# Attention megakernel on one Trainium2 core: the MLP's first layer as plain float32 products, attended sums in two buffers, new orders of work

## The chip, the cores and the metric

The program runs on one core of one Trainium2 chip. The metric is the device time of one execution in microseconds (us). The kernel before was timed three times: median 1316.7 us, lowest 1314.85, highest 1319.64.

## What is computed

The input `x` holds 128 batches of 128 time steps of 128 features (8.4 MB), `adj` is one 128 x 128 matrix. Four blocks follow each other, each with a residual sum and a layer norm over the features. Cut to what matters here:

```
x = _layernorm(x + _L0_gnn_ref(...))   # two graph convolutions, then LSTMs over windows of 1 to 4 steps
x = _layernorm(x + _L1_gnn_ref(...))   # attention with 4 heads, masked by adj == 0
x = _layernorm(x + _L2_gnn_ref(...))   # aggregation, then a two-layer MLP with batch norms
x = _layernorm(x + _L3_gnn_ref(...))   # three masked graph products

# inside _L1_gnn_ref
scores = jnp.einsum('bhid,bhjd->bhij', q, k) / np.sqrt(HEAD_DIM) + mask
attn = jax.nn.softmax(scores, axis=-1)
out = jnp.einsum('bhij,bhjd->bhid', attn, v)

# inside _L2_gnn_ref
agg = jnp.einsum('nm,bmd->bnd', A_hat, features)
x = agg.reshape(-1, d)
h = jax.nn.relu(_batchnorm(x @ W1.T + b1, g1, be1))   # W1 is 256 x 128: the first layer
out = h @ W2.T + b2
```

The batch norm over all 16384 rows of `x @ W1.T` closes a stage: nothing of the second layer can start before the first layer is done for every batch.

## The kernel before

Features or time steps lie on the 128 partitions. The work is one program of three stages.

**Early stage** (up to about 671 us): graph convolutions and LSTMs, in 16 units of 8 batches over three lanes, with the order of each engine written out in tables (`PE_ORDER`, `ACT_ORDER`, ...). The change leaves it alone.

**Attention stage** (about 671 to 1038 us): 32 groups of 4 batches (`GROUPS`, `GB`). It holds the attention, the second layer norm, the aggregation and the MLP's first layer. Every engine runs a loop of "heads" (`groups`): in head H it goes through its list once, and an entry `(what, part, late)` works on group H - late. Heads 0 to 7 are unrolled, 8 to 31 are a hardware loop of two heads per turn, the rest is unrolled again. The lists set the order on each engine, and semaphores tie the engines together:

- PE (list `ATTENTION`): `turn` (transpose of the group, L1410), `keys` (L1414), `queries` (L1417), `values` (L1421), `mask` (bfloat16 products that fill the score banks with the mask, L1433), `scores` (L1442), `probT` 0 to 3 (transposes of the probabilities, one for each batch, L1448), `attend` 0 to 3 (L1456), `back` (transposes, L1463), `aggregate` (L1472) and `first` 0 and 1 (the two halves of the first layer, by `mm3`, L408 to L410).
- DVE: `max` and `sub` by halves of two batches (L1102, L1107), `sum` (L1116), `recip` (L1122), `add` (the attended sums times the reciprocals, into `y_f`, L1128), `stats` (layer norm statistics, L513), `agg_low` (L1141) and `stats_of` (batch norm statistics of the first layer, L1147).
- ACT: copies out of PSUM by `copy` (L795), `exp` (L883), the scaled queries (L875), `norm` (the layer norm into `x2_f`, L899).
- POOL: `copy` of the input (L728), `padd` (residual sum into `y_f`, L738), `rstd` (L499 to L518 and L745), and once `split_late_weights` (L754), which waits on ACT.

PSUM has 8 banks of 512 float32 columns: banks 0 to 3 hold the scores of a group, banks 4 to 7 are shared by the other products, by the table `HOME`. `bank_free` makes PE wait until the last user of a bank has been read.

`mm3` emulates a float32 product with three products of the faster format fp32r, over high and low parts of both operands. So the first layer needs each aggregate twice: ACT copies the high part out of PSUM ("aggregated"), and DVE subtracts it from the sum in PSUM for the low part ("agg_low"), after which the three products can start:

```python
pe.matmul(out, wt[0], mv[0], start=start, stop=False)
pe.matmul(out, wt[1], mv[0], start=False, stop=False)
return pe.matmul(out, wt[0], mv[1], start=False, stop=stop)
```

All other products of the stage but the mask are plain float32. The profile shows such a product as two records on PE.

There is one buffer `y_f` for the attended sums. `add` of a group (DVE) waits until `norm` of the group before (ACT) has read it (`wait_if(dve, x2_kept, g)`).

**Late stage** (from about 1038 us): the second layer, its batch norm, the last block. The change leaves it alone.

Of the kernel before, what the change touches and what calls it, by code (L numbers as in the profile page):

```python
# [176 lines left out]
def gnn_stack(nc, x_sbd, adj, adjT, Wg0, bg0, Wg1, bg1, WihT, WhhT, bih, bhh, Wqkv, W1T, b1, g1, be1,  # L177
# [53 lines left out]
    with ctx:  # L231
# [12 lines left out]
        def batch_sems(name):  # L244
# [96 lines left out]
        kept_r = Area(sb("kept_rounded", 4 * GC + 2 * 2 * P, F32R))  # L341
        w1_r = pair(kept_r, 2 * P)
        assert kept_r.whole.shape[1] + 14 * P <= (LANES - 1) * 4 * LC
# [4 lines left out]
        splits2 = [("w1", w1_r)]  # L348
# [6 lines left out]
        fm = Area(mid.enter_context(nc.sbuf_tensor("attention_scratch", [P, 18 * GC], F32)))  # L355
# [7 lines left out]
        y_f, x2_f = fm.take(GC), fm.take(GC)  # L363
# [185 lines left out]
        late_hi, late_lo = sem("late_hi"), sem("late_lo")  # L549
        agg_sums, agg_hi, agg_lo = sem("agg_sums"), sem("agg_hi"), sem("agg_lo")  # L550
# [123 lines left out]
        def _(pool):  # L674
# [43 lines left out]
            def do(what, part, g, place):  # L718
                if what == "copy":
# [14 lines left out]
                    if isinstance(g, int) and g == 3:  # L734
                        split_late_weights()
                if what == "padd":
                    pool.wait_ge(y_made, g + 1)
                    nc.gpsimd.tensor_tensor(y_f, y_f, xcols(g), ALU.add).then_inc(y_sums, 1)  # L738
# [12 lines left out]
            def split_late_weights():  # L751
                for n, (name, (hi, lo)) in enumerate(splits2):
                    pool.wait_ge(late_hi, n + 1)
                    nc.gpsimd.tensor_tensor(lo, raw2[name], f32(hi), ALU.subtract).then_inc(late_lo, 1)  # L754

            groups(pool, [("rstd", 0, 4), ("copy", 0, 0), ("padd", 0, 3)], do, pairs=4)
# [36 lines left out]
        def _(act):  # L793
# [63 lines left out]
            def do(what, part, g, place):  # L857
                if what == "turned":
# [5 lines left out]
                    if isinstance(g, int) and g == 3:  # L864
                        act.wait_ge(late_weights_in, 16 * LATE)
                        for name, (hi, _) in splits2:
                            copy(hi, raw2[name]).then_inc(late_hi, 1)
# [25 lines left out]
                if what == "norm":  # L893
# [4 lines left out]
                    for b in range(GB):  # L898
                        ins = nc.scalar.activation(x2_f[:, b * P:(b + 1) * P], y_f[:, b * P:(b + 1) * P], ACT.Identity,  # L899
                                                   bias=shift_cols[:, b:b + 1], scale=rstd[:, b:b + 1])  # L900
                    ins.then_inc(x2_kept, 1)
                if what == "aggregated":
# [3 lines left out]
                    copy(agg_r[place][0], home("aggregate")).then_inc(agg_hi, 1)  # L906
                if what == "first":
# [56 lines left out]
        def _(dve):  # L964
# [131 lines left out]
            def do(what, part, g, place):  # L1096
# [6 lines left out]
                if what == "sub":  # L1103
# [8 lines left out]
                    if isinstance(g, int) and g == 1 and part == 1:  # L1112
                        hat_scaled()
                if what == "sum":
# [8 lines left out]
                if what == "add":  # L1123
                    dve.wait_ge(inverted, g + 1)
                    dve.wait_ge(att_turned, g + 1)
                    wait_if(dve, x2_kept, g)
                    parts = [ap.rearrange("q (n d) -> q n d", d=DH) for ap in (y_f, home("back"))]
                    nc.vector.tensor_tensor(parts[0], parts[1], rden.unsqueeze(2).broadcast_to([P, GB * HEADS, DH]),  # L1128
                                            ALU.mult).then_inc(y_made, 1)
                if what == "stats":  # L1130
# [5 lines left out]
                    ln_sums(y_f, 0, GB).then_inc(att_work, 1)  # L1136
                if what == "agg_low":
# [440 lines left out]
```

## Time and profile before

| | |
|---|---|
| median of 3 runs | 1316.7 us (1314.85 to 1319.64) |
| time of the profiled execution | 1315.01 us |
| its span, first to last instruction | 1313.3 us |
| PE busy | 1239.9 us, 94% |
| DVE busy | 1029.2 us, 78% |
| ACT busy | 979.2 us, 75% |
| POOL busy | 324.9 us, 25% |
| mean granted clock of TensorE | 0.978 |

The time of the profiled execution is 1.7 us more than its span; the rest lies before the first and after the last instruction. "Busy" adds up the intervals in which an engine had work in flight. PE's products are pipelined, each is shown longer than the distance to the next, so on PE the distance from start to start says more than the duration. The granted clock is 1.00 where TensorE has its full clock (2.4 GHz) and 0.50 at the lower level (1.2 GHz).

### The profile page before, as it was taken

What the parts mean: (1) busy time and instruction counts of PE and PEld (TensorE: products, weight loads), DVE (VectorE), ACT (ScalarE), POOL (GpSimd) and SP (SyncE); (2) the same over time, 40 slices, a digit from 0 to 9 for tenths busy, and PEclk for the clock granted to TensorE, in tenths of its full rate; (3) what the DMA queues carried; (4) which work ended last, traced back from release to release, by engine and by line L of the source; (5) the groups of instructions that cost most, each with busy time, mean ns of one, the idle gap of its engine ahead of it and who ended that gap; (6) DMA issues with size and microseconds to landing.
All of it is one profiled execution on the core that took longest, in us unless ns stands there. A gap on an engine that the chain in (4) does not pass through costs nothing. (4 is left out here: it accounts for less than half of the span.)

```text
span 1313.3 us, 27129 instructions
## 1 busy us (share of the span) xinstructions
PE 1239.9 (94%) x9076; PEld 987.4 (75%) x9076; DVE 1029.2 (78%) x2412; ACT 979.2 (75%) x1905; POOL 324.9 (25%) x618
## 2 busy tenths in 40 slices
PE   7999999999999999998678999999999697999997
PEld 6799989989998998897656777777777333555553
DVE  3778777878787787777567999999999577778784
ACT  5876787687668768775357999999998584777776
POOL 0111121112112121211113443344443101232322
PEclk9999999999999999999898999999999797999999
DMA  3000100100010010001000000000000001222221
GB/s 129 1 1 17 33 1 1 33 17 1 17 33 1 1 33 16 1 1 35 1 1 18 26 25 24 24 31 25 24 24 25 32 0 26 72 87 85 91 80 57
DMA packets 19997, 37.80 MB, mean 29 GB/s; under 512 B 3408, under 2 KB 5328, under 8 KB 19792
## 3 DMA queue, kind: packets, MB, share of 16 engines
q1 hardware_dynamic: 19920, 36.80, 8.6%
q8 instruction: 46, 0.75, 0.3%
q14 instruction: 31, 0.25, 0.1%
HBM read 20.01 MB, written 16.78 MB: 28 GB/s over the span
## 5 line engine op out<-in xcount | busy, mean ns | idle before, releaser
L839 ACT ACTIVATE early_scratch<-banks,consts 128x256 f32<-128x256 f32 (+2 forms) x624 | 310.5, 566 | 107.2 <-PE banks L410 103.9
L408 PE MATMUL banks<-early_rounded 128*128 128x256 f32 (+2 forms) x1040 | 344.2, 331 | 20.3 <-DVE early_rounded L1040 17.5
L410 PE MATMUL banks<-early_rounded 128*128 128x256 f32 (+2 forms) x1040 | 339.2, 326 | 0.0
L409 PE MATMUL banks<-early_rounded 128*128 128x256 f32 (+2 forms) x1040 | 339.1, 326 | 0.0
L408 PEld LDWEIGHTS banks<-early_rounded 128*128 128x128 f32 x1040 | 198.1, 190 | 38.0 <-issue 13.5
L410 PEld LDWEIGHTS banks<-early_rounded 128*128 128x128 f32 x1040 | 197.9, 190 | 13.1
L695 POOL CAST early_rounded<-early_scratch 128x336 fp32r<-128x336 f32 (+2 forms) x160 | 92.3, 587 | 466.3 <-DVE early_scratch L1035 466.3
L409 PEld LDWEIGHTS banks<-early_rounded 128*128 128x128 f32 x1040 | 197.9, 190 | 12.0
L795 ACT ACTIVATE attention_scratch<-banks 128x512 f32<-128x512 f32 x256 | 139.1, 604 | 31.0 <-PE banks L1456 18.6
L846 ACT ACTIVATE early_scratch<-early_scratch 128x336 f32<-128x336 f32 (+2 forms) x176 | 87.7, 517 | 47.3 <-DVE early_scratch L1026 32.4
L1035 DVE TENSOR_TENSOR early_scratch<-early_scratch 128x336 f32<-128x336 f32 (+2 forms) x176 | 95.5, 553 | 31.6 <-ACT early_scratch L846 28.0
L1040 DVE TENSOR_TENSOR early_rounded<-early_scratch,early_rounded 128x336 fp32r<-128x336 f32 (+2 forms) x160 | 95.1, 600 | 30.1 <-POOL early_rounded L695 30.1
L1336 PEld LDWEIGHTS banks<-early_scratch 128*128 128x128 f32 x768 | 95.1, 195 | 3.7 <-POOL early_rounded L685 0.8
L1336 PE MATMUL banks<-early_scratch 128*128 128x128 f32 x768 | 96.3, 278 | 0.7 <-DMA early_scratch<-in_x_dram 0.5
L1515 PE MATMUL banks<-kept_scratch,late_scratch 128*128 128x384 f32 x256 | 90.5, 498 | 0.7 <-DVE late_scratch L1259 0.7
L774 POOL TENSOR_TENSOR late_scratch<-late_scratch,consts 128x8 f32<-128x8 f32 (+1 forms) x36 | 53.9, 1497 | 145.0 <-DVE late_scratch L1228 145.0
L1022 DVE TENSOR_TENSOR early_scratch<-early_scratch 128x256 f32<-128x256 f32 (+2 forms) x96 | 50.8, 529 | 49.0 <-ACT early_scratch L839 48.6
L1522 PE MATMUL banks<-late_scratch,kept_scratch 128*128 128x512 f32 x192 | 88.1, 595 | 0.6
L1515 PEld LDWEIGHTS banks<-kept_scratch,late_scratch 128*128 128x128 f32 x256 | 49.6, 194 | 42.4 <-issue 16.3
L518 POOL TENSOR_TENSOR consts<-consts 128x4 f32<-128x4 f32 (+1 forms) x48 | 60.3, 1256 | 79.8 <-DVE consts L492 77.3
L1116 DVE TENSOR_REDUCE attention_scratch<-attention_scratch 128x8 f32<-128x1024 f32 x64 | 77.0, 1205 | 0.5 <-ACT attention_scratch L883 0.5
L954 ACT ACTIVATE late_scratch<-late_scratch,consts 128x128 f32<-128x128 f32 x128 | 52.7, 483 | 31.9 <-POOL consts L780 31.9
(157 smaller groups left out, 2304.8 us busy)
## 6 DMA issues: line engine op xcount, KB each, us to landing
early_scratch<-in_x_dram SPq DMA_DIRECT2D x16, 512.0 KB, 3.6
x_away<-attention_scratch SPq DMA_DIRECT2D x32, 256.0 KB, 2.0
late_scratch<-x_away SPq DMA_DIRECT2D x32, 256.0 KB, 2.7
out_dram<-late_scratch SPq DMA_DIRECT2D x32, 256.0 KB, 2.0
x_all<-in_WihT_dram SPq DMA_DIRECT2D x1, 1024.0 KB, 8.4
x_all<-in_WhhT_dram SPq DMA_DIRECT2D x1, 768.0 KB, 9.9
wqkv<-in_Wqkv_dram SPq DMA_DIRECT2D x1, 192.0 KB, 7.0
kept_scratch<-in_W_dram SPq DMA_DIRECT2D x1, 192.0 KB, 2.4
```

The costliest lines, as they stand in the source:

```text
L408: pe.matmul(out, wt[0], mv[0], start=start, stop=False)
L409: pe.matmul(out, wt[1], mv[0], start=False, stop=False)
L410: return pe.matmul(out, wt[0], mv[1], start=False, stop=stop)
L695: nc.gpsimd.tensor_copy(view(dst[0]), view(src)).then_inc(states_hi[lane], 1)
L795: return nc.scalar.activation(dst, src, ACT.Copy)
L839: nc.scalar.activation(gate_f[lane][gate][:, 0:cols], bank(bank_set("lstm", n, unit), gate)[:, 0:cols], ACT.Tanh if gate == G else ACT.Sig ...
L846: nc.scalar.activation(gate_f[lane][G][:, 0:cols], cell_f[lane][:, 0:cols], ACT.Tanh)\
L1035: nc.vector.tensor_tensor(view(src), like_windows(gate_f[lane][O], step), like_windows(gate_f[lane][G], step), ALU.mult).then_inc(states[l ...
L1040: nc.vector.tensor_tensor(view(dst[1]), view(src), f32(view(dst[0])), ALU.subtract)\
L1336: ins = pe.matmul(out[:, b * P:(b + 1) * P], src[:, at:at + P], moving, start=n != 2, stop=n != 2 or b == LB // 2 - 1)
L1515: pe.matmul(banks[:, 2 + part, 0:3 * P], x3_f[place][:, part * P:(part + 1) * P], raw2["adjk"], start=True, stop=True).then_inc(mixed, 1)
L1522: ins = pe.matmul(by_batch(banks[:, 1, :], GB), raw2["w3"][:, k * P:(k + 1) * P], mixes[:, :, k, :], start=k == 0, stop=k == 2)
```

## The change

The first layer's products become one plain float32 product for each half, straight from `raw2["w1"]` and one float32 copy of the aggregate (`agg_f`). With that the low part of the aggregate (`agg_low` on DVE), the split of the weight (ACT and `split_late_weights` on POOL) and their semaphores go. `y_f` gets a second buffer, chosen by `place` (the group's parity), and `add` waits for the `norm` of two groups before. The lists of all four engines and the table `HOME` are new.

```diff
-        HOME = {("aggregate", 0): 7, ("attend", 0): 4, ("attend", 1): 4, ("attend", 2): 4, ("attend", 3): 4,
-                ("back", 0): 4, ("first", 0): 6, ("first", 1): 5, ("keys", 0): 6, ("probT", 0): 4, ("probT", 1): 4,
-                ("probT", 2): 6, ("probT", 3): 5, ("queries", 0): 7, ("turn", 0): 7, ("values", 0): 5}
+        HOME = {("aggregate", 0): 7, ("attend", 0): 7, ("attend", 1): 7, ("attend", 2): 7, ("attend", 3): 7,
+                ("back", 0): 7, ("first", 0): 5, ("first", 1): 6, ("keys", 0): 5, ("probT", 0): 5, ("probT", 1): 4,
+                ("probT", 2): 4, ("probT", 3): 6, ("queries", 0): 6, ("turn", 0): 4, ("values", 0): 4}
...
-        agg_r = [pair(kept_r, GC) for _ in range(2)]
+        agg_f = [aggregates.take(GC) for _ in range(2)]
...
-        y_f, x2_f = fm.take(GC), fm.take(GC)
+        y_f, x2_f = [fm.take(GC) for _ in range(2)], fm.take(GC)
...
-                    if isinstance(g, int) and g == 3:
-                        split_late_weights()
...
-            groups(pool, [("rstd", 0, 4), ("copy", 0, 0), ("padd", 0, 3)], do, pairs=4)
+            groups(pool, [("padd", 0, 4), ("rstd", 0, 4), ("copy", 0, 0)], do, pairs=4)
...
-                    copy(agg_r[place][0], home("aggregate")).then_inc(agg_hi, 1)
+                    copy(agg_f[place], home("aggregate")).then_inc(agg_kept, 1)
...
-            groups(act, [("keys", 0, 1), ("exp", 0, 2), ("queries", 0, 1), ("exp", 1, 2), ("probT", 0, 2),
-                          ("values", 0, 1), ("first", 0, 5), ("turned", 0, 0), ("probT", 1, 2), ("probT", 3, 2),
-                          ("probT", 2, 2), ("aggregated", 0, 4), ("att", 0, 2), ("first", 1, 5), ("norm", 0, 3)], do, pairs=4)
+            groups(act, [("probT", 2, 3), ("norm", 0, 4), ("att", 0, 3), ("first", 1, 6), ("keys", 0, 1),
+                          ("values", 0, 1), ("exp", 0, 2), ("queries", 0, 1), ("first", 0, 5), ("turned", 0, 0),
+                          ("exp", 1, 2), ("aggregated", 0, 4), ("probT", 1, 2), ("probT", 0, 2), ("probT", 3, 2)], do, pairs=4)
...
-                    wait_if(dve, x2_kept, g)
-                    parts = [ap.rearrange("q (n d) -> q n d", d=DH) for ap in (y_f, home("back"))]
+                    wait_if(dve, x2_kept, g - 1)
+                    parts = [ap.rearrange("q (n d) -> q n d", d=DH) for ap in (y_f[place], home("back"))]
...
-                    nc.vector.tensor_tensor(agg_r[place][1], home("aggregate"), f32(agg_r[place][0]), ALU.subtract)\
-                      .then_inc(agg_lo, 1)
...
-            groups(dve, [("add", 0, 2), ("stats_of", 0, 5), ("stats_of", 1, 5), ("sum", 0, 1), ("stats", 0, 2),
-                          ("sum", 1, 1), ("max", 0, 0), ("max", 1, 0), ("agg_low", 0, 3), ("recip", 0, 1),
-                          ("sub", 0, 0), ("sub", 1, 0)], do, pairs=4)
+            groups(dve, [("sum", 0, 1), ("sum", 1, 1), ("stats_of", 0, 8), ("max", 0, 0), ("recip", 0, 1),
+                          ("sub", 0, 0), ("max", 1, 0), ("add", 0, 1), ("sub", 1, 0), ("stats_of", 1, 8),
+                          ("stats", 0, 1)], do, pairs=4)
...
-            ATTENTION = [("aggregate", 0, 5), ("attend", 1, 3), ("attend", 0, 3), ("attend", 3, 3), ("attend", 2, 3),
-                         ("first", 1, 6), ("keys", 0, 1), ("queries", 0, 1), ("back", 0, 3), ("values", 0, 1),
-                         ("first", 0, 5), ("mask", 0, 1), ("probT", 0, 2), ("scores", 0, 1), ("turn", 0, 0),
-                         ("probT", 1, 2), ("probT", 3, 2), ("probT", 2, 2)]
+            ATTENTION = [("probT", 3, 3), ("scores", 0, 2), ("probT", 2, 3), ("attend", 0, 3), ("keys", 0, 1),
+                         ("attend", 1, 3), ("attend", 3, 3), ("attend", 2, 3), ("first", 1, 6), ("values", 0, 1),
+                         ("back", 0, 3), ("queries", 0, 1), ("first", 0, 5), ("turn", 0, 0), ("aggregate", 0, 4),
+                         ("probT", 0, 2), ("probT", 1, 2), ("mask", 0, 1)]
...
-                    pe.wait_ge(agg_lo, g + 1)
-                    mm3(pe, home(what, part), cut(w1_r, part * P, (part + 1) * P), agg_r[place])\
-                      .then_inc(w1_sums[part], 1)
+                    pe.wait_ge(agg_kept, g + 1)
+                    pe.matmul(home(what, part), raw2["w1"][:, part * P:(part + 1) * P], agg_f[place], start=True,
+                              stop=True).then_inc(w1_sums[part], 1)
```

Line numbers in the rows below are those of each version: what is L1410, L1414, L1417, L1421, L1433, L1442, L1448, L1456, L1463 and L1472 before is L1392, L1396, L1399, L1403, L1415, L1424, L1430, L1438, L1445 and L1454 after it, and the three products of `mm3` (L408 to L410) become one at L1459.

One head of PE in the steady part, from the attends on. Before, the four attends of a group (16 small products of 32 columns each) stand together:

```order
L1456 MATMUL banks<-attention_scratch 32x128 x16
L408 MATMUL banks<-kept_rounded 128x512
L409 MATMUL banks<-kept_rounded 128x512
L410 MATMUL banks<-kept_rounded 128x512
L1414 MATMUL banks<-attention_scratch,wqkv 128x512
L1417 MATMUL banks<-attention_scratch,wqkv 128x512
```

After it, from the scores on:

```order
L1424 MATMUL banks<-attention_scratch 128x128 x16
L1430 MATMUL banks<-consts,attention_scratch 128x128 x4
L1438 MATMUL banks<-attention_scratch 32x128 x4
L1396 MATMUL banks<-attention_scratch,wqkv 128x512
L1438 MATMUL banks<-attention_scratch 32x128 x12
L1459 MATMUL banks<-aggregates,kept_scratch 128x512
```

The keys now stand between the first attend and the other three, the first layer is one product, and the scores of a group have moved behind `probT` 3 of the group before.

The first heads on PE, before, from the values of group 0 on:

```order
L1421 MATMUL banks<-wqkv,attention_scratch 128x128 x4
L1433 MATMUL banks<-mask,ident_bf 32x512 x16
L1442 MATMUL banks<-attention_scratch 128x128 x16
L1410 MATMUL banks<-consts,attention_scratch 128x128 x4
L1414 MATMUL banks<-attention_scratch,wqkv 128x512
```

and after it, from the values of group 0 on:

```order
L1403 MATMUL banks<-wqkv,attention_scratch 128x128 x4
L1399 MATMUL banks<-attention_scratch,wqkv 128x512
L1392 MATMUL banks<-consts,attention_scratch 128x128 x4
L1415 MATMUL banks<-mask,ident_bf 32x512 x16
L1424 MATMUL banks<-attention_scratch 128x128 x16
```

The transpose of group 1 (L1392) now stands ahead of the mask and the scores of group 0.

## Rows read from the trace of the kernel before

**Rows 1.** Windows: us, busy us (x instructions) of PE, PEld, DVE, ACT, POOL, clock, DMA, GB/s
```profile
705.30:712.10 6.80, 6.61 (x70) 5.42 (x70) 5.96 (x10) 4.61 (x9) 4.32 (x11) 0.61 0.07 26
...
720.46:993.20 272.74, 272.74 (x3384) 211.02 (x3380) 262.73 (x388) 249.38 (x469) 113.00 (x286) 1.00 0.07 25
...
1026.90:1031.20 4.30, 3.85 (x12) 3.04 (x13) 1.36 (x3) 1.76 (x4) 0.00 (x0) 0.50 0.16 61
```

**Rows 2.** Timeline of PE, one steady head; columns: start us, us, then the instructions
```profile
838.68 1.08 PE L1456 MATMUL banks<-attention_scratch 128*32 128x128 f32 x32
839.70 0.50 PE L408 MATMUL banks<-kept_rounded 128*128 128x512 f32 x1
...
840.50 1.02 PE L1414 MATMUL banks<-attention_scratch,wqkv 128*128 128x512 f32 x2
841.35 1.02 PE L1417 MATMUL banks<-attention_scratch,wqkv 128*128 128x512 f32 x2
842.21 0.60 PE L1463 MATMUL banks<-consts,attention_scratch 128*128 128x128 f32 x4
842.65 1.06 PE L1421 MATMUL banks<-wqkv,attention_scratch 128*128 128x128 f32 x8
843.46 0.48 PE L408 MATMUL banks<-kept_rounded 128*128 128x512 f32 x1
843.78 0.40 PE L409 MATMUL banks<-kept_rounded 128*128 128x512 f32 x1
844.01 0.40 PE L410 MATMUL banks<-kept_rounded 128*128 128x512 f32 x1
844.34 0.43 PE L1433 MATMUL banks<-mask,ident_bf 32*32 32x512 bf16 x16
...
848.20 1.06 PE L1472 MATMUL banks<-kept_scratch,attention_scratch 128*128 128x128 f32 x8
849.18 1.08 PE L1456 MATMUL banks<-attention_scratch 128*32 128x128 f32 x32
```

**Rows 3.** Waits of all engines in 720 to 980 us: total us, times, longest
```profile
DVE attention_scratch L1128 <- ACT attention_scratch L899: 9.4, 25, 0.5
```

**Rows 4.** Groups of DVE in 720 to 980 us: busy us, mean ns, idle before
```profile
L1141 DVE TENSOR_TENSOR kept_rounded<-banks,kept_rounded 128x512 fp32r<-128x512 f32 x25 | 17.0, 681 | 0.3 <-ACT kept_rounded L795 0.3
```

**Rows 5.** Timeline of PE, a head with no first layer behind the attends
```profile
714.46 1.12 PE L1414 MATMUL banks<-attention_scratch,wqkv 128*128 128x512 f32 x2
715.42 1.02 PE L1417 MATMUL banks<-attention_scratch,wqkv 128*128 128x512 f32 x2
```

**Rows 6.** Timelines of the first heads: POOL, DVE and PE
```profile
677.99 0.52 PE L1410 MATMUL banks<-consts,attention_scratch 128*128 128x128 f32 x3 [0.53 <-POOL attention_scratch L728]
...
678.88 1.21 DVE L1102 TENSOR_REDUCE consts<-banks 128x8 f32<-128x1024 f32 x1
...
696.48 0.72 POOL L754 TENSOR_TENSOR kept_rounded<-kept_scratch,kept_rounded 128x256 fp32r<-128x256 f32 x1 [9.50 <-ACT kept_rounded L795]
...
698.57 0.88 DVE L513 BATCH_NORM_STATS2 consts<-attention_scratch 128x6 f32<-128x128 f32 x4 [4.39 <-POOL attention_scratch L738]
...
705.29 0.66 PE L1433 MATMUL banks<-mask,ident_bf 32*32 32x512 bf16 x16 [3.62 <-DVE attention_scratch L1107]
```

**Rows 7.** Timelines of DVE: the maxima of groups 5 and 31, and the end
```profile
732.35 1.22 DVE L1102 TENSOR_REDUCE consts<-banks 128x8 f32<-128x1024 f32 x1
...
1005.27 1.22 DVE L1102 TENSOR_REDUCE consts<-banks 128x8 f32<-128x1024 f32 x1
...
1019.36 0.69 DVE L1128 TENSOR_TENSOR attention_scratch<-banks,attention_scratch 128x512 f32<-128x512 f32 x1 [2.68 <-ACT attention_scratch L899]
...
1034.04 1.90 DVE L1158 BATCH_NORM_AGGREGATE consts<-kept_scratch 128x2 f32<-128x192 f32 x2
```

**Rows 8.** Timeline of ACT in one steady head
```profile
853.78 1.05 ACT L883 ACTIVATE attention_scratch<-attention_scratch 128x1024 f32<-128x1024 f32 x1
```

More of the change, by code:

```diff
@@ L338, in gnn_stack @@
         early.close()
-        kept_r = Area(sb("kept_rounded", 4 * GC + 2 * 2 * P, F32R))
-        w1_r = pair(kept_r, 2 * P)
-        assert kept_r.whole.shape[1] + 14 * P <= (LANES - 1) * 4 * LC
+        aggregates = Area(sb("aggregates", 2 * GC))
+        assert aggregates.whole.shape[1] + 14 * P <= (LANES - 1) * 4 * LC
         kept = Area(sb("kept_scratch", 14 * P + GROUPS * 18))
@@ L733, in do @@
                         prepare()
-                    if isinstance(g, int) and g == 3:
-                        split_late_weights()
                 if what == "padd":
                     pool.wait_ge(y_made, g + 1)
-                    nc.gpsimd.tensor_tensor(y_f, y_f, xcols(g), ALU.add).then_inc(y_sums, 1)
+                    nc.gpsimd.tensor_tensor(y_f[place], y_f[place], xcols(g), ALU.add).then_inc(y_sums, 1)
                 if what == "rstd":
@@ L749, in prepare @@
                   .then_inc(hat_pow, 1)
[L751 to L754, printed above, removed]
-            groups(pool, [("rstd", 0, 4), ("copy", 0, 0), ("padd", 0, 3)], do, pairs=4)
+            groups(pool, [("padd", 0, 4), ("rstd", 0, 4), ("copy", 0, 0)], do, pairs=4)
             pool.wait_ge(bn_var, 1)
@@ L863, in do @@
                     copy(xT_f, home("turn")).then_inc(xT_kept, 1)
[L864 to L867, printed above, removed]
                 if what == "keys":
@@ L898, in do @@
                     for b in range(GB):
-                        ins = nc.scalar.activation(x2_f[:, b * P:(b + 1) * P], y_f[:, b * P:(b + 1) * P], ACT.Identity,
+                        ins = nc.scalar.activation(x2_f[:, b * P:(b + 1) * P], y_f[place][:, b * P:(b + 1) * P], ACT.Identity,
                                                    bias=shift_cols[:, b:b + 1], scale=rstd[:, b:b + 1])
@@ L1113, in do @@
                         hat_scaled()
+                    if isinstance(g, int) and g == 2 and part == 1:
+                        hat_made()
                 if what == "sum":
@@ L1135, in do @@
                     wait_if(dve, shift2, g)
-                    ln_sums(y_f, 0, GB).then_inc(att_work, 1)
-                if what == "agg_low":
-                    if isinstance(g, int) and g == 0:
-                        hat_made()
-                    dve.wait_ge(agg_hi, g + 1)
-                    nc.vector.tensor_tensor(agg_r[place][1], home("aggregate"), f32(agg_r[place][0]), ALU.subtract)\
-                      .then_inc(agg_lo, 1)
+                    ln_sums(y_f[place], 0, GB).then_inc(att_work, 1)
                 if what == "stats_of":
@@ L1377, in _ @@
             banks_free(len(ORDER))
-            ATTENTION = [("aggregate", 0, 5), ("attend", 1, 3), ("attend", 0, 3), ("attend", 3, 3), ("attend", 2, 3),
-                         ("first", 1, 6), ("keys", 0, 1), ("queries", 0, 1), ("back", 0, 3), ("values", 0, 1),
-                         ("first", 0, 5), ("mask", 0, 1), ("probT", 0, 2), ("scores", 0, 1), ("turn", 0, 0),
-                         ("probT", 1, 2), ("probT", 3, 2), ("probT", 2, 2)]
-            DRAINED = {"turn": [xT_kept], "keys": [k_kept], "aggregate": [agg_lo], "queries": [q_kept], "values": [v_kept],
+            ATTENTION = [("probT", 3, 3), ("scores", 0, 2), ("probT", 2, 3), ("attend", 0, 3), ("keys", 0, 1),
+                         ("attend", 1, 3), ("attend", 3, 3), ("attend", 2, 3), ("first", 1, 6), ("values", 0, 1),
+                         ("back", 0, 3), ("queries", 0, 1), ("first", 0, 5), ("turn", 0, 0), ("aggregate", 0, 4),
+                         ("probT", 0, 2), ("probT", 1, 2), ("mask", 0, 1)]
+            DRAINED = {"turn": [xT_kept], "keys": [k_kept], "aggregate": [agg_kept], "queries": [q_kept], "values": [v_kept],
                        "back": [y_made], "probT": probT_kept, "first": first_kept, "attend": [att_kept] * GB}
```

8 lines of the change are left out of this document (2 added, 6 removed).

## The prediction

> **What bounds the kernel now.** I read the windows first, to see which engine fills the attention stage, the only one the change touches; then the timeline of PE in one steady head, to see how the head's time is made up; then the waits and groups of DVE, the next engine; last the timelines of the first heads and of the end of the stage, where the pipeline fills and empties.
>
> In the windows, the stretch from the transpose of group 5 (720.46) to that of group 31 (993.2) holds 26 heads in 272.74 us, 10.49 us a head. PE is busy in all of it, DVE in 262.73 us (10.1 a head), ACT in 249.38 (9.6) [rows 1]. A busy share alone would not prove that PE is the bound, since its products overlap. The timeline does: one head goes from the attends at 838.68 to the next at 849.18, and each block of products starts when the one before has streamed its columns. Keys take 0.85 us from start to start for 512 columns, queries 0.86 [rows 2], and none of these rows has an idle time with a releaser behind it. DVE, in contrast, has one wait a head, about 0.38 us before "add", for ACT's norm (9.4 us in 25 times) [rows 3]; that norm itself stands on ACT behind copies that wait for PE. So PE sets the pace, and DVE follows 0.4 us behind.
>
> **The first layer on PE.** Before, values and the half "first 0" take 842.65 to 844.34, 1.69 us, and "first 1" behind the attends takes 839.70 to 840.50, 0.80 us; together 2.49 [rows 2]. Each is three fast products of 0.23 us (843.78 to 844.01). Now each half is a plain float32 product of 512 columns, as keys and queries are: 0.86 us. What lies around changes too. Behind attends the first full-size block is 0.10 longer: keys directly behind attends take 714.46 to 715.42, 0.96 us, where the queries after them take 0.86 [rows 5]. A change from full-size to small products costs as much: 0.33 us from the last fast product to the mask instead of 0.23 [rows 2]; it stays, ahead of the mask, in whatever block stands there. Values, 512 columns in 8 records, I take at 0.89, since the fast product behind them no longer overlaps them. New: 0.89 + 0.86 + 0.96 + 0.10 = 2.81, so **+0.32 us a head**. Bounds: +0.14 if only the bare blocks change (0.86 + 0.96 against 0.80 + 0.88), +0.42 if each plain product also pays 0.05 more of its own.
>
> **The lone attend on PE.** The new list puts keys between the first attend of a group and the other three. So PE enters and leaves the small shape once more a head. From rows: the aggregate ahead of the attends takes 848.20 to 849.18, 0.98 us, 0.09 over my 0.89 for the same columns; behind them a block is 0.10 longer [rows 5]; and the attends take 1.02 us (838.68 to 839.70), where 16 products of 128 columns, four side by side, would be as long as one of 512, 0.86: 0.16 for the start and end of the group [rows 2]. **+0.35 us a head.** Bounds: 0 if the neighbours hide it (never less, since no shape change goes), 0.45 if the exit costs more for a group of four. The Trainium skill says the same of the kind ("TensorEngine Tiling (Array Packing)", Key Properties: changing the tiling mode drains TensorE), and speaks against this part of the change; by the array's depth of 128 cycles, which "TensorE: Matmul & The Clock Gate" (Step-by-step) gives for a drain, an estimate is 0.053 us for each of two more changes at 2.4 GHz, 0.11 a head, and the sum below would be 6.2 us lower. The rows show about three times as much, so they decide.
>
> All other blocks of a head are the same products in another order. 10.49 + 0.32 + 0.35 = 11.16 us a head, and over 26 heads **+17.4 us**.
>
> **What DVE, ACT and POOL give.** "agg_low" goes: 0.68 us long, 0.6 from start to start, each head [rows 4]. DVE's need falls to about 9.5 us. At nothing: PE covers it, and DVE was not last; if PE did not cover it, it would be worth 0.6 a head. The second `y_f` takes away the 0.38 us wait of "add" [rows 3], on the same non-critical engine: nothing as well. What is late next for "add" is "back" of its own group, since the list now has it in the same head as "max" and "sub" of the next group. The queue behind it on DVE is "sub" 1, the batch norm statistics and "stats"; who waits is the mask on PE and the exponentials on ACT. Counting from the start of `probT` 3: back ends near 6.8, "sub" 1 near 8.8, the mask starts near 10.8. That covers it by 2 us. `norm` moves one head later and has the second buffer for that.
>
> **The first heads.** Before, POOL waited 9.50 us for ACT's high part of the weight at L754, with the residual sum of group 0 behind it, so DVE stood 4.39 us before "stats" of group 0 [rows 6]. L754 goes: -4.4. Against that the transpose of group 1 now stands ahead of the mask and scores of group 0; it starts at 677.99, waiting for POOL. 0.44 + 0.36 + 1.10 later, and 0.3 for the result to land, DVE can take the first maximum at 680.2 instead of 678.88 [rows 6]: +1.4. **-3.0 us.** Bounds: 0, if DVE finds another wait; -5.7, if the stall of 3.62 us before the mask at 705.29 also goes and with it the stretch of 6.8 us at a mean clock of 0.61 behind it [rows 1, 6], 2.7 us longer than at 1.00.
>
> **The end of the stage.** From the last maximum at 1005.27 to the closing of the statistics at 1034.04 are 28.8 us [rows 7], a chain through group 31. Its "add" waited 2.68 us for the norm of group 30. Two buffers end that wait, but ACT now copies the attended sums of group 31 behind that same norm, so most of it moves there. "Stats" of group 30 stands about 1.6 us nearer to the last maximum, and the last scores have no transpose ahead of them (0.4): **-2.0 us**, bounds +1.0 and -2.7 - 0.4. The last aggregate and products run at the lower clock before (0.50 from 1026.90 to 1031.20 [rows 1]), and will again; at that level a plain product costs 1.7 us, which the upper bound takes in.
>
> **The sum.** 17.4 - 3.0 - 2.0 = +12.4. The profiled execution took 1315.0 us, so 1327.4; the median of three runs is 1.7 above that execution, and I give 1328 us. A measurement of this kernel can tell about 0.3% (4 us) from no change.
>
> **Rivals.**
>
> 1. The saving of the fast products was small and the shape changes hide: +0.14 a head and a free lone attend give +3.6, the ends -5.0 or more: -1.4, and with half of the lone attend +3: 1314 to 1320. The change then doesn't show in the time. For it: the blocks of products overlap in the records. Against it: 0.98 and 0.96 are starts, not modelled ends. 15%.
>
> 2. The other side, faster: not PE but the loop "add", residual, statistics, norm, "add" over the single `y_f` sets the pace, and PE's 0.09 to 0.16 us around the small shapes are waits that follow from it. It decides from the point where PE's need is below 10.49 - 0.38. Then the second buffer and the lost "agg_low" would bring the head to about 10.1, and 26 x -0.4 - 5 = -15: 1301 us. For it: the wait of 0.38 comes every head. Against it: all gaps on PE are alike in each head and sit at shape changes, also in the first heads, where DVE is not near [rows 5]. 10%.
>
> 3. A new wait of PE: `probT` 3 stands between the mask and the scores, and needs the second exponentials of its group, which run on ACT (1.05 us [rows 8]) behind queries, "first" and the transposed input. By the count above they end about 0.4 us before PE comes. If ACT is 0.8 later, PE waits 0.4 a head with the scores behind it: +10.4 more, 1338 us. 13%.
>
> **Chances.** The forecast has the remaining 62%; its own range is 1321 to 1335. Faster by over 0.3%: rival 2, 0.10. Within 0.3%: rival 1, 0.15. Slower: the forecast and rival 3, 0.75. For 8 in 10 the range reaches down into rival 1, to 1318, and up towards rival 3, to 1337.
>
> **What would show it.** In the profile after: one product of the first layer lasts 0.86 us from start to start, 0.96 behind the attends; the lone attend adds about 0.35, seen as a block of 0.35 to 0.4 for four products and 0.96 for the keys behind it; a head takes 11.1 to 11.2 us, by the distance of the transposes; PE has no idle time with a releaser; DVE waits about 1.6 us a head, before "add" for the "back" products or before "max" for the scores; POOL has no 9.5 us wait. I am wrong if the head is at or below 10.5 us (then PE was not the bound), or above 11.4 with an idle time of PE before L1430.

## The result and the profile after

The changed kernel takes 1332.2 us (median of four runs, 1331.4 to 1333.5) against 1316.7 before (1314.9 to 1319.6): ratio 1.0118, interval 1.0103 to 1.0132. It is slower by 1.2%. The profiled execution took 1331.42 us, 16.4 more than that of before; that difference is what I account for here.

First the windows of the changed kernel: a stretch of the first heads, the steady stretch, the end of the stage (columns as in [rows 1]).

```profile
705.30:712.10 6.80, 6.80 (x107) 4.79 (x107) 5.78 (x10) 5.14 (x10) 3.03 (x10) 1.00 0.02 4
720.00:1005.00 285.00, 283.32 (x3243) 193.52 (x3242) 239.94 (x347) 245.56 (x457) 108.51 (x276) 1.00 0.06 24
1023.40:1050.40 27.00, 19.02 (x130) 10.40 (x130) 20.46 (x37) 16.92 (x33) 7.69 (x21) 0.94 0.08 30
```

In the steady stretch PE is busy for all but 1.7 of 285 us and DVE for 84% of it, where it was 96% [rows 1]. PE is still the bound, and by more. In the first window the granted clock is 1.00, where it was 0.61 before [rows 1]. Now PE's timeline over more than one head (start us, us, instructions). The lines moved: `turn` is L1392 now, `keys` L1396, `values` L1403, `mask` L1415, `scores` L1424, `probT` L1430, `attend` L1438, `aggregate` L1454, `first` L1459.

```profile
841.17 0.43 PE L1415 MATMUL banks<-mask,ident_bf 32*32 32x512 bf16 x16
841.53 0.66 PE L1430 MATMUL banks<-consts,attention_scratch 128*128 128x128 f32 x4
...
843.22 0.66 PE L1430 MATMUL banks<-consts,attention_scratch 128*128 128x128 f32 x4
843.81 0.43 PE L1438 MATMUL banks<-attention_scratch 128*32 128x128 f32 x8
844.16 1.12 PE L1396 MATMUL banks<-attention_scratch,wqkv 128*128 128x512 f32 x2
845.22 0.86 PE L1438 MATMUL banks<-attention_scratch 128*32 128x128 f32 x24
846.01 1.13 PE L1459 MATMUL banks<-aggregates,kept_scratch 128*128 128x512 f32 x2
846.98 1.05 PE L1403 MATMUL banks<-wqkv,attention_scratch 128*128 128x128 f32 x8
...
849.16 1.02 PE L1459 MATMUL banks<-aggregates,kept_scratch 128*128 128x512 f32 x2
850.02 0.60 PE L1392 MATMUL banks<-consts,attention_scratch 128*128 128x128 f32 x4
...
852.32 0.43 PE L1415 MATMUL banks<-mask,ident_bf 32*32 32x512 bf16 x16
852.90 0.54 PE L1430 MATMUL banks<-consts,attention_scratch 128*128 128x128 f32 x3
```

Three things are to be seen. A plain product of the first layer (L1459) takes 0.86 us from start to start, 0.97 behind the attends, where three fp32r products took 0.80 and 0.88 [rows 2]. The lone attend (L1438 x8) takes 0.35, and the keys behind it (L1396) 1.06 where they took 0.85 [rows 2]. And the mask (L1415) takes 0.36 at 841.17, as in [rows 2], but 0.58 at 852.32: 0.22 us in which nothing is waited for. That comes in every second head of the hardware loop, 11 times in all.

The maxima of groups 0, 5 and 31 and the closing of the statistics on DVE, the counterparts of [rows 6, 7]:

```profile
680.76 1.23 DVE L1088 TENSOR_REDUCE consts<-banks 128x8 f32<-128x1024 f32 x1 [1.21 <-PE banks L1424]
...
730.92 1.23 DVE L1088 TENSOR_REDUCE consts<-banks 128x8 f32<-128x1024 f32 x1 [0.73 <-PE banks L1424]
...
1023.38 1.21 DVE L1088 TENSOR_REDUCE consts<-banks 128x8 f32<-128x1024 f32 x1
...
1050.38 1.02 DVE L1140 BATCH_NORM_AGGREGATE consts<-kept_scratch 128x2 f32<-128x192 f32 x1
```

They cut the 16.4 us into three. The first heads: maximum 5 is at 730.92 for 732.35, -1.4. The 26 heads from there: 292.46 for 272.92, that is 11.25 for 10.50 us a head, +19.5. The end: 27.0 for 28.8, -1.8. Together +16.3. Of the first part, +0.6 lies ahead of the stage, in work that the change leaves alone: the first transposes of the stage start at 671.97 for 671.37, so from there to maximum 5 the kernel gained 2.0.

The waits of 727 to 1010 us (total, times, longest) show who follows whom:

```profile
ACT attention_scratch L785 <- PE banks L1430: 22.9, 25, 1.1
DVE attention_scratch L1116 <- issue: 21.2, 14, 1.6
DVE attention_scratch L1116 <- PE banks L1445: 18.5, 11, 1.7
```

DVE's "add" (L1116) now waits 1.6 us a head. In 11 of the 25 heads the row names "back" (L1445) on PE, in the other 14 nothing ("issue"); the norm of [rows 3] is named in none.

### The profile page after: what moved, and what is told of

It reads as the page before. It is cut to its first block, busy times and chain, and to the rows that moved or that the text cites. A ratio compares the mean times of both kernels' runs of the same rounds, so it can differ in the third digit from the quotient of the medians.

```text
span 1329.7 us, 26944 instructions
## 1 busy us (share of the span) xinstructions
PE 1262.2 (95%) x9012; PEld 972.9 (73%) x9012; DVE 1012.8 (76%) x2380; ACT 980.8 (74%) x1904; POOL 323.0 (24%) x617
## 4 chain that ended last, share of the span: by engine, by line
PE 85%; DVE 7%; ACT 4%; issue 2%; POOL 1%; DMA 1%; SPq 0%; ACTq 0%; DVEq 0%; POOLq 0%
PE banks L406 11%; PE banks L407 11%; PE banks L408 11%; PE banks L1495 6%; PE banks L1502 6%; PE banks L1318 6%; PE banks L1430 5%; PE banks L1471 5%; PE banks L1459 4%; PE banks L1438 3%; PE banks L1424 3%; PE banks L1396 3%; PE banks L1403 2%; PE banks L1454 2%; PE banks L1399 2%; ACT early_scratch L829 2%
## 5 line engine op out<-in xcount | busy, mean ns | idle before, releaser
L408 PE MATMUL banks<-early_rounded 128*128 128x256 f32 (+2 forms) x1040 | 339.6, 327 | 0.0
L408 PEld LDWEIGHTS banks<-early_rounded 128*128 128x128 f32 x1040 | 198.5, 191 | 13.2
L785 ACT ACTIVATE attention_scratch<-banks 128x512 f32<-128x512 f32 x256 | 142.3, 605 | 45.1 <-PE banks L1430 28.9
L1088 DVE TENSOR_REDUCE consts<-banks 128x8 f32<-128x1024 f32 x64 | 77.9, 1217 | 6.4 <-PE banks L1424 5.2
L733 POOL TENSOR_TENSOR attention_scratch<-attention_scratch,x_all 128x512 f32<-128x512 f32 x32 | 41.1, 1286 | 169.6 <-DVE attention_scratch L1116 169.6
L1430 PE MATMUL banks<-consts,attention_scratch 128*128 128x128 f32 x512 | 75.6, 280 | 4.6 <-ACT attention_scratch L869 2.1
```

The lines of the kernel that those rows point to most:

```text
L785: return nc.scalar.activation(dst, src, ACT.Copy)
L1430: ins = pe.transpose(home(what, part)[:, h * P:(h + 1) * P], heads_of(prob[part // 2])[:, h, part % 2, :], ident)
```

## The experiments

Each of the twelve was timed beside the kernel before, whose median was 1315.4 to 1316.6 us there; the ratios are against those. The last three columns are from one execution each. A head is the distance of the maxima of groups 5 and 31 over 26; the end runs from there to the closing of the statistics.

| run | us | ratio, interval | max 5 | head | end |
|---|---|---|---|---|---|
| kernel before | 1316.7 | | 732.35 | 10.50 | 28.8 |
| kernel after | 1332.2 | 1.0118 (1.0103 to 1.0132) | 730.92 | 11.25 | 27.0 |
| e1 | 1322.0 | 1.0047 (1.0033 to 1.0062) | 727.26 | 10.82 | 31.5 |
| e2 | 1323.7 | 1.0054 (1.0040 to 1.0069) | 731.52 | 10.92 | 27.2 |
| e3 | 1331.4 | 1.0115 (1.0099 to 1.0130) | 731.62 | 11.16 | 28.4 |
| e9 | 1349.2 | 1.0252 (1.0236 to 1.0268) | 734.13 | 11.68 | 30.2 |
| e4 | 1331.2 | 1.0111 (1.0094 to 1.0128) | 733.62 | 10.95 | 31.9 |
| e13 | 1327.3 | 1.0090 (1.0074 to 1.0106) | 734.51 | 10.93 | 28.6 |
| e11 | 1315.3 | 0.9996 (0.9987 to 1.0005) | 734.70 | 10.51 | 27.6 |
| e5 | 1314.7 | 0.9996 (0.9986 to 1.0005) | 731.47 | 10.49 | 28.2 |
| e6 | 1314.2 | 0.9983 (0.9973 to 0.9993) | 728.27 | 10.50 | 32.4 |
| e8 | 1322.3 | 1.0038 (1.0024 to 1.0051) | 734.00 | 10.58 | 32.5 |
| e10 | 1342.4 | 1.0200 (1.0183 to 1.0217) | 735.58 | 11.37 | 31.7 |
| e12 | 1311.6 | 0.9961 (0.9949 to 0.9973) | 728.30 | 10.49 | 29.4 |

**e1: the plain first layer alone,** in the orders, banks and single sum of before (the edit in short).

```diff
-   ("agg_low", 0, 3) on DVE, split_late_weights on ACT and POOL, mm3(...) for "first"
+   pe.matmul(out, raw2["w1"] half, agg_f[place]) for "first"
```

> The kernel before with only the first layer changed (plain float32 product, no low part of the aggregate, no split of the weight); lists, banks and the one y_f as before. Theory (PE sets the head's pace): a head of 10.49 + 0.32 = 10.81 us, 26 heads +8.3, the first heads -4.4 as POOL no longer waits at L754: 1320 to 1322 us. Rival (DVE's loop sets the pace): a head of 10.1 or less, 1302 us or less. Rival (the fast products saved nothing): a head of 10.49 to 10.6, 1312 to 1316.

A head is 0.33 us longer: the first term, alone. Its maximum 5 is 5.1 us earlier than before. 1.3 of that lies ahead of the stage (first transposes at 670.10 for 671.37); the rest came with the weight's split, which is gone here. The end is 2.7 longer, with the granted clock at 0.57 in four microseconds of it where it was 1.00 before. DVE waits 1.3 us a head there, 28.5 in 22 times before "add", by the rows for the norm.

**e2: the attends in one block,** in the kernel after.

```diff
- ("attend", 0, 3), ("keys", 0, 1), ("attend", 1, 3)
+ ("keys", 0, 1), ("attend", 0, 3), ("attend", 1, 3)
```

> The changed kernel with the first attend put behind the keys, so that the four attends stand together again; nothing else. Theory (one more visit to the small shape costs 0.35 us a head): the head falls from 11.25 to about 10.9, 26 to 31 heads give -9 to -11 us against the changed kernel, 1321 to 1323 us. Rival (the neighbours hide the visit): no change, 1331 to 1333.

8.5 us faster than after, just under the 9 to 11 expected, and 0.33 a head: the second term. PE's timeline shows where it lay:

```profile
851.52 0.66 PE L1430 MATMUL banks<-consts,attention_scratch 128*128 128x128 f32 x4
852.01 1.02 PE L1396 MATMUL banks<-attention_scratch,wqkv 128*128 128x512 f32 x2
852.97 1.08 PE L1438 MATMUL banks<-attention_scratch 128*32 128x128 f32 x32
853.98 1.12 PE L1459 MATMUL banks<-aggregates,kept_scratch 128*128 128x512 f32 x2
```

The transposes before the keys fall from 0.59 to 0.49, since they no longer end at a small shape; keys and the sixteen attends together take 1.97 for 2.20.

**e9: the lone attend alone,** in the kernel before.

```diff
- ("attend", 1, 3), ("attend", 0, 3), ("attend", 3, 3), ("attend", 2, 3), ("first", 1, 6), ("keys", 0, 1)
+ ("attend", 0, 3), ("keys", 0, 1), ("attend", 1, 3), ("attend", 3, 3), ("attend", 2, 3), ("first", 1, 6)
```

> The kernel before with the keys moved between the first attend and the other three, nothing else. Theory (a visit costs 0.35 us): a head of 10.83, +9 to +11 us, 1326 to 1328. Rival (only the changed kernel's order pays for it): 1316 to 1318. If PE now waits at the moved keys, more than 1328.

```profile
840.46 0.43 PE L1456 MATMUL banks<-attention_scratch 128*32 128x128 f32 x8
840.82 1.12 PE L1414 MATMUL banks<-attention_scratch,wqkv 128*128 128x512 f32 x2
841.87 0.86 PE L1456 MATMUL banks<-attention_scratch 128*32 128x128 f32 x24
842.66 0.50 PE L408 MATMUL banks<-kept_rounded 128*128 128x512 f32 x1
...
846.40 0.50 PE L408 MATMUL banks<-kept_rounded 128*128 128x512 f32 x1 [0.59 <-ACT attention_scratch L795]
```

Attend, keys and attends take 2.20 us where attends and keys took 1.87 [rows 2]: 0.33 again. The other 0.85 of this head is a wait I had not priced: keys and "first" 0 share bank 6, and in this list ACT's copy of the keys comes late for "first" 0. As a price for the lone attend the total misses; its rows are the price.

**e3: the mask at the start of PE's list,** in the kernel after.

```diff
- ATTENTION = [("probT", 3, 3), ... ("probT", 0, 2), ("probT", 1, 2), ("mask", 0, 1)]
+ ATTENTION = [("mask", 0, 2), ("probT", 3, 3), ... ("probT", 0, 2), ("probT", 1, 2)]
```

> The changed kernel with PE's list rotated by one: the mask is now the first entry (late 2) and no longer the last, so PE does the same products in the same order but its loop ends behind two blocks of probT instead of behind the mask. Theory: the 0.22 us in which every second head of the changed kernel is longer is PE's branch at the end of the loop, which the mask's 16 products are too short to cover; it goes or shrinks, the 12 turns of the loop give -2.6 us, 1329 to 1330. Rival (probT 3 waits for its exponentials): every second head stays 0.22 longer, 1332.

PE's order is the same, only the loop's end lies elsewhere. Its mask at 852.11 is followed at 852.48, and 0.36 or 0.37 us holds in all heads of the loop:

```profile
851.14 1.04 PE L1430 MATMUL banks<-consts,attention_scratch 128*128 128x128 f32 x8
852.11 0.43 PE L1415 MATMUL banks<-mask,ident_bf 32*32 32x512 bf16 x16
852.48 0.66 PE L1430 MATMUL banks<-consts,attention_scratch 128*128 128x128 f32 x4
```

So the extra 0.22 us of every second head belongs to the loop's end. That the branch itself is what costs it is argued, not shown: it comes once a turn of two heads, and the unrolled heads do not have it. The rival of the expectation, a wait for the exponentials, falls, since their order is the same here. The 26 heads are 2.4 us shorter, but maximum 5 comes 0.7 later and the end takes 1.4 more, so the time moved by 0.8 only and missed the 1329 to 1330 expected. Up to 20.4 us behind the last maximum the end runs as in the kernel after, block for block; the 1.4 us come behind that, where the granted clock is 0.72 for 1.00:

```profile
1045.70:1049.70 4.00, 2.97 (x5) 0.95 (x3) 1.75 (x3) 1.79 (x3) 0.00 (x0) 0.72 0.00 0
```

and the same stretch of the kernel after:

```profile
1047.40:1051.40 4.00, 1.59 (x4) 0.30 (x2) 3.10 (x5) 1.60 (x3) 0.00 (x0) 1.00 0.00 1
```

**e4: the fast products and low parts back,** in the new orders (the edit in short; "agg_low" behind the sums in DVE's list).

```diff
- pe.matmul(out, raw2["w1"] half, agg_f[place])
+ mm3(...), with ("sum", 1, 1), ("agg_low", 0, 3) on DVE and split_late_weights at group 3
```

> The kernel after with the three fast products of the first layer and the low parts of the aggregates put back; its orders, banks and two attended sums stay. Theory (the plain products cost PE 0.32 us a head; DVE has slack): a head falls from 11.25 to 10.92 us, POOL's wait for the high part of the weight is back in the first heads (up to +3), so 1323 to 1326 us. Rival (the new orders leave DVE no room, so that the low parts, 0.68 us a head, are waited for by PE): a head stays at 11.1 or more, 1330 us or more.

The head falls by 0.30, as expected, and the time does not: a miss. 7.8 us are gained in the middle, 2.7 lost in the first heads (the weight's split is back) and 4.9 at the end. DVE's timeline there:

```profile
1042.34 0.69 DVE L1141 TENSOR_TENSOR kept_rounded<-banks,kept_rounded 128x512 fp32r<-128x512 f32 x1 [5.71 <-ACT kept_rounded L795]
1042.95 0.69 DVE L1147 BATCH_NORM_STATS2 kept_scratch<-x_all 128x6 f32<-128x512 f32 x1
...
1049.47 0.69 DVE L1147 BATCH_NORM_STATS2 kept_scratch<-first_all 128x6 f32<-128x512 f32 x1
```

The last low part waits for ACT, and behind it in DVE's queue stand twelve statistics of 0.6 us, ready long before.

**e13: these statistics nearer,** in e4.

```diff
- ("stats_of", 0, 8) ... ("stats_of", 1, 8)
+ ("stats_of", 0, 5) ... ("stats_of", 1, 5)
```

> The kernel with the fast products put back in the new orders (the run e4_fast_products_back), with DVE's batch statistics of the first layer five groups behind the maxima as in the kernel before, not eight. In e4 a head took 10.95 us but the end of the stage 31.9, since twelve of these statistics (0.6 us each) stood in DVE's queue behind a low part that waited 5.7 us for ACT. Theory: these twelve shrink to about six, so the end takes 27 to 29 us, a head stays at 10.95, 1326 to 1328 us. Rival (the end is set by something else): 1330 us or more.

The end falls from 31.9 to 28.6, the head stays, the time falls by 3.9 us. The queue was the cause of these 3.3 us. The 1.6 us by which the end is still longer than in the kernel after were tried in no run; 8 to 12 us behind the last maximum the granted clock is 0.67 in e4 and 0.66 in e13, and 1.00 in the kernel after.

**e11: all three costs taken out,** e13 with the edits of e2 and e3.

```diff
+ ATTENTION = [("mask", 0, 2), ("probT", 3, 3), ("scores", 0, 2), ("probT", 2, 3), ("keys", 0, 1), ("attend", 0, 3), ...
```

> The run e13_statistics_nearer with, besides, the attends in one block and the mask at the start of PE's loop: the new orders, banks and two sums without the three costs found. Theory (fast products 0.32, lone attend 0.33 and exposed loop branch 0.11 us a head are all of the 0.75 by which a head got longer, and they add up): a head at 10.50 us, as before; 1315 to 1320 us by its ends. Rival (the costs overlap, or another lies in the new orders): a head at 10.65 or more, 1321 us or more.

10.51 us a head and 1315.3 us: the kernel before, in quite another order and with other banks. The three costs are all that a head got longer by, and they add up.

**e5: two attended sums alone,** in the kernel before (POOL also waits for the norm before it makes the next reciprocal deviations).

```diff
- y_f, x2_f = fm.take(GC), fm.take(GC)
+ y_f, x2_f = [fm.take(GC) for _ in range(2)], fm.take(GC)
- wait_if(dve, x2_kept, g)
+ wait_if(dve, x2_kept, g - 1)
```

> The kernel before with the second attended sum alone. Theory (PE sets the pace): DVE's wait of 9.4 us before the add for ACT's norm shrinks or goes, a head stays at 10.50 us, 1316 us within 2. Rival 2 of the prediction (the loop over the single sum sets the pace): a head at 10.2 or less, 1308 us or less.

No difference in the time, and none in the head. The waits before "add" in 727 to 1005 us, in the kernel before:

```profile
DVE attention_scratch L1128 <- ACT attention_scratch L899: 10.1, 27, 0.5
```

and in e5:

```profile
DVE attention_scratch L1129 <- ACT attention_scratch L900: 5.6, 12, 0.5
DVE attention_scratch L1129 <- issue: 4.3, 15, 0.4
```

The name changed in 15 of 27 heads, the wait did not: 9.9 us in all for 10.1. The rows of one head show what else "add" needs just then (kernel before first, then e5; L1464 is "back" there):

```profile
843.01 0.69 DVE L1128 TENSOR_TENSOR attention_scratch<-banks,attention_scratch 128x512 f32<-128x512 f32 x1 [0.34 <-ACT attention_scratch L899]
...
851.88 0.60 PE L1464 MATMUL banks<-consts,attention_scratch 128*128 128x128 f32 x4
852.57 0.69 DVE L1129 TENSOR_TENSOR attention_scratch<-banks,attention_scratch 128x512 f32<-128x512 f32 x1 [0.27 <-issue]
```

"Back" starts on PE 0.69 us ahead of this "add"; before, it started 0.80 ahead (842.21 in [rows 2]). So "back" and the norm end at nearly the same time, and with the norm out of the way "add" by these rows still waits for "back". In the expectation "shrinks or goes" missed, the head did not. Rival 2 of the prediction falls with this: the loop over the single sum is cut open at "add", and the head stays.

**e6: the weight's split one group earlier,** in the kernel before, on ACT and POOL.

```diff
- if isinstance(g, int) and g == 3:
+ if isinstance(g, int) and g == 2:
```

> The kernel before with the weight of the first layer split one group earlier (group 2 and not 3) on ACT and POOL. Theory (the term of the first heads: POOL's wait of 9.5 us for ACT's high part holds up DVE by 4.4 us and through it PE): the wait at POOL's subtraction shrinks below 5 us, the maxima from group 5 on come 3 to 4.4 us earlier, a head stays at 10.50: 1312 to 1313 us. Rival (the stall is only moved to another group): maximum of group 5 within 1 us of before, 1316 us.

POOL's subtraction now waits 1.87 us where it waited 9.50 [rows 6]:

```profile
688.30 0.72 POOL L754 TENSOR_TENSOR kept_rounded<-kept_scratch,kept_rounded 128x256 fp32r<-128x256 f32 x1 [1.87 <-ACT kept_rounded L795]
```

Maximum 5 is 4.1 us earlier and the head is unchanged. With the stall the slow stretch behind it went too: the granted clock in 705.3 to 712.1 us is 1.00 for 0.61 [rows 1], so the 4.1 us are the worth of both. Only 1 to 2 us of it reach the time, less than expected, for the end takes 3.6 more. Its windows (columns as in [rows 1]):

```profile
1005.30:1009.30 4.00, 1.38 (x9) 0.94 (x8) 4.00 (x6) 3.91 (x7) 1.29 (x1) 0.84 0.19 70
1009.30:1013.30 4.00, 4.00 (x23) 3.77 (x25) 2.12 (x6) 1.80 (x3) 2.49 (x9) 0.50 0.00 0
```

and the same stretch of the kernel before:

```profile
1009.30:1013.30 4.00, 1.39 (x10) 0.98 (x10) 4.00 (x6) 3.87 (x7) 1.29 (x1) 1.00 0.17 66
1013.30:1017.30 4.00, 3.96 (x54) 3.19 (x53) 2.94 (x8) 2.97 (x6) 2.49 (x9) 1.00 0.02 4
```

Both wait for the last exponentials with the same instructions, busy 1.38 and 1.39 of 4 us; in the one the granted clock then falls to the 1.2 GHz level, in the other it stays at 2.4. Of the 3.6 us, 2.9 lie there: from the last maximum to the first-layer product behind the attends it is 13.7 us (1001.29 to 1015.01) for 10.8 (1005.27 to 1016.10).

**e8 and e10: the mask beside the scores,** in the kernel before, to save one return from the small shape. In e8 the first quarter of the transposed probabilities (`probT` 0, which the expectations call the first third) stands ahead of both, in e10 behind both.

```diff
- ("mask", 0, 1), ("probT", 0, 2), ("scores", 0, 1), ("turn", 0, 0)
+ ("probT", 0, 2), ("mask", 0, 1), ("scores", 0, 1), ("turn", 0, 0)     # e8
+ ("mask", 0, 1), ("scores", 0, 1), ("probT", 0, 2), ("turn", 0, 0)     # e10
```

> The kernel before with the first third of the transposed probabilities ahead of the mask, so that mask and scores, both of the small shape, stand together. Theory (each return to the full shape costs PE about 0.1 us): one return less, 0.1 to 0.25 us a head, 10.25 to 10.4 us, 1310 to 1314 us. Rival (a step between two kinds of small product costs as much as one to the full shape): a head at 10.50, 1316 us.

> The kernel before with the mask directly ahead of the scores and the first third of the transposed probabilities behind both, so that it waits for no exponentials (in the run e8_mask_next_to_scores it stood ahead of both and waited 0.2 us for them). Theory (one return from the small shape to the full one less): a head at 10.35 to 10.42 us, 1312 to 1315 us. Rival (a change among small shapes costs as much): 10.50 and 1316 us.

Both missed, and upwards. In e8 the transposes come before their exponentials:

```profile
846.50 0.40 PE L410 MATMUL banks<-kept_rounded 128*128 128x512 f32 x1
846.98 0.63 PE L1448 MATMUL banks<-consts,attention_scratch 128*128 128x128 f32 x4
847.53 0.43 PE L1433 MATMUL banks<-mask,ident_bf 32*32 32x512 bf16 x16
847.90 1.17 PE L1442 MATMUL banks<-attention_scratch 32*128 32x128 f32 x32
849.00 0.66 PE L1410 MATMUL banks<-consts,attention_scratch 128*128 128x128 f32 x4
```

The product ahead of the transposes takes 0.48 or 0.39 us to the next block, in turns, for 0.24 without a wait. From it to the transpose L1410 are 2.50 us in this head, 2.44 in the next, for 2.38 in the kernel before (844.01 [rows 2] to 846.39). Without the wait these would be 2.26 and 2.29, by this estimate 0.1 us less than before: the return was saved, and the wait cost more. In e10:

```profile
845.68 0.44 PE L1433 MATMUL banks<-mask,ident_bf 32*32 32x512 bf16 x16
846.31 1.17 PE L1442 MATMUL banks<-attention_scratch 32*128 32x128 f32 x32 [0.20 <-ACT attention_scratch L875]
...
847.90 0.60 PE L1410 MATMUL banks<-consts,attention_scratch 128*128 128x128 f32 x4
848.83 1.63 PE L1448 MATMUL banks<-consts,attention_scratch 128*128 128x128 f32 x12 [0.33 <-ACT attention_scratch L795]
```

Here the scores reach PE before ACT's scaled queries (L875), and the later transposes before ACT's copy. The transposes between mask and scores were the cover of that wait. What a step from one small shape to another costs by itself stays open; the mask takes 0.37 to the scores in e8 and 0.36 to the transposes in [rows 2].

**e12: e5 and e6 together,** a version to beat both kernels.

> The kernel before with the second attended sum and the weight split one group earlier, the two parts that by themselves cost nothing in a steady head. Alone, the first measured 0.9996 of before and the second 0.9983. Theory (the two lie in different places, the first heads and the end of the stage, and add up): a head at 10.50 us, the maximum of group 5 about 4 us earlier than in the kernel before, the end of the stage 28 us, or some 3.5 more where TensorE's clock falls in it, as it did in e6_split_one_head_earlier: 1310 to 1314 us, a ratio of 0.996 to 0.999. Rival (they trade against each other, or the clock always falls): 1315 us or more.

1311.6 us, ratio 0.9961 (0.9949 to 0.9973): the fastest of all. Maximum 5 is 4.1 us earlier than before, the head is the same, and the end, though the clock falls in it too (0.68 in a stretch of 4 us), takes 29.4 us, 3.0 less than in e6. The second sum alone shortened the end by 0.6 (e5); how much of the rest is the clock, which stood at 0.50 in that stretch of e6, no run tells.

## Why the prediction was right, and where it missed

The direction and the range held, and the mechanism but for the steps named below. The point was 4 us low, by +12.4 against +16.4: 2.1 of it in the 26 heads (+19.5 for +17.4), 1.6 in the first heads, 0.2 at the end.

- **PE as the bound: right.** e5 opens the loop over the single sum and the head stays, e11 finds the old head again in new orders, and DVE waits 1.6 us a head, as forecast.
- **"The second `y_f` takes away the 0.38 us wait of 'add'": this step failed,** without a price. The wait stays in e5, 9.9 us for 10.1, since "back" on PE ends when the norm does. The view had named the one of the two that came last.
- **The first layer, +0.32 a head: right.** 0.33 in e1, 0.30 in e4.
- **The lone attend, +0.35: right,** 0.33 in e2, and in the rows of e9. What was to be seen of it was off in one row: the keys take 1.06 for the 0.96 given, as they stand both behind and ahead of a small block. The drain of 128 cycles in the Trainium skill ("TensorE: Matmul & The Clock Gate", Step-by-step) gave an estimate of 0.11 for the two changes of shape. The direction agrees, the size does not: two such drains are a third of what a visit costs here.
- **"All other blocks of a head are the same products in another order": this step failed.** The forecast head was 11.16, the measured one 11.25. The blocks are the same (e3: 11.16), but the new list ends PE's loop behind the short mask. Before, it ended behind twelve transposes of 1.31 us, and no gap showed; now 0.22 us shows in every second head, +2.4 over the stage. An order of work has a place where the loop turns, and I had not priced it.
- **The first heads, -3.0: too much,** -1.4 measured. The first maximum came 1.9 us later, not 1.4; 0.6 of that is the later start of the stage, so the term itself was right (1.3): the transpose of group 1 waits for POOL and starts 6.62 us behind the first transposes in both kernels (677.99 and 678.59). From the first maximum to maximum 5 the kernel gained 3.3 us, not 4.4. The same distance shrank by 4.4 in e1 and by 4.7 in e6. What the new orders take back is the lone attend: four of them (689.95, 699.26, 709.88 and 720.21 in the kernel after) lie ahead of maximum 5, and the sum priced the 26 heads behind it only. At 0.33 each that is an estimate of 1.3 us. e2 bears it out: three heads from mask to mask take 31.35 us there (697.98 to 729.33) for 32.16 (696.56 to 728.72). The 4.4 was right in size, but it stands for more than the step it was given for. The forecast kept the stretch at a clock of 0.61 apart, as a bound of 2.7 us more; in the kernel after, in e1 and in e6 it went with the stall (1.00), and both together gave the 4.4 to 4.7.
- **The end, -2.0: the number right, in part by luck.** The last aggregate starts 20.4 us behind the last maximum for 21.9 before (1027.13), -1.4. What follows it hangs on the clock: 6.6 us in the kernel after, 7.9 in e3 with the same blocks, 6.9 before. With e3's clock the end would have been -0.4.
- **DVE's and POOL's savings at nothing: right in a steady head.** e4 and e13 show the low parts' other side: at the end of the stage a low part held up a queue and cost 3.3 us.
- **Rival 3, a wait of PE for the exponentials: did not come.** The wait lies the other way, ACT's copy for the transposes, 22.9 us in 25 times.

## What to carry to other kernels

When the bound engine is full, price a reordering by its seams: each visit to another shape, what stands ahead of the loop's turn, and which late value a block was covering. Two such seams of 0.33 and 0.09 us a head, with 0.33 for the dearer products, made this kernel 1.2% slower, and taking all three out gave it back. Count the heads that pay: those in the fill of the pipeline pay too. A wait is put down to the event that came last; what the engine also needs at that moment has to be looked up before the wait is called gone. A gain in the fill of a pipeline has to be followed to the end of its drain, where a queue or the clock may take it.

## What the runs showed of the hardware

- A block of four small-shape products set apart from its twelve neighbours costs TensorE 0.33 us (a head of 11.25 us after, 10.92 in e2; 2.20 us for 1.87 in the rows of e9).
- A plain float32 product of 512 columns takes 0.86 us from start to start, an fp32r product of the same size 0.23 (843.78 to 844.01 in [rows 2]).
- The turn of PE's loop shows as 0.22 us when the block ahead of it is a mask of 0.36 us, and not at all behind transposes of 1.31 us (before) or 0.97 us (e3).
- At the wait for the last exponentials at the end of the stage, 1.9 us long, with much the same instructions around it, the granted clock stayed at 1.00 in the kernel before and in e5 and fell to the lower level in e1, e6, e8, e9 and e12 (0.50 to 0.70 over the 4 us that followed). With the fall the end took 29.4 to 32.5 us, without it 28.2 and 28.8. These are one execution each, and the clock differs between executions of one kernel too: the kernel before, timed 23 times beside e4, took 1313.8 to 1319.1 us, and the 11 times above 1316 us all have a mean granted clock of 0.976 or 0.977, the 12 below 0.977 to 0.980. So some microseconds of such a kernel's time turn on the clock; why it falls in one execution and not in the other, no run tells.
